# Attention value products in every unit, in place of two units' in every second one

## The edit

The value product of unit `u-1` is issued in every unit from 1 on, behind the transposed scores of unit `u`; only the last unit's is left for the end of the step. The wait for `qk_lo_ok`, which stands ahead of the first product into `pR`, moves from unit 10 to unit 9. The four buffers of `probs` (`UR = 4`), and everything that the other engines are told to do, stay as they are.

```diff
                     if todo:
                         scores(todo.pop(0))
-                    if on(bk) and u and u % 2 == 0:
-                        if u == 10 and on(f):
+                    if on(bk) and u:
+                        if u == 9 and on(f):
                             pe.wait_ge(qk_lo_ok, 3 * n(f))
-                        values(u - 2)
                         values(u - 1)
                     if u < 3 and on(f):
                         project(u)
...
                 if on(bk):
-                    values(UNITS - 2)
                     values(UNITS - 1)
```

## The program it belongs to

```python
h = patch_tokens(x, W, b, cls)                 # 16 x 50 x 192
h = concatenate([h, txt], axis=1)              # 16 x 178 x 192
h = h + attention(layernorm(h))                # 12 heads of 16, softmax(q k^T / 4 + 1) v, output projection
h = h + experts(layernorm(h))                  # 8 experts, top 2 of them per token, 192 -> 768 -> 192
...
attn = jnp.einsum('bhqd,bhkd->bhqk', q, k) + 1.0
attn = jax.nn.softmax(attn, axis=-1)
out = jnp.einsum('bhqk,bhkd->bhqd', attn, v)
```

## The kernel as it stood

| | |
|---|---|
| time of the profiled execution | 750.88 us |
| span | 749.1 us |
| TensorE matmul busy | 620.5 us (83%) |
| TensorE weight load busy | 519.7 us (69%) |
| VectorE busy | 408.0 us (54%) |
| ScalarE busy | 304.4 us (41%) |
| GpSimd busy | 303.2 us (40%) |
| granted TensorE clock, mean | 0.839 |
| value products (line 594): first and last start | 93.6 and 436.3 us |

### Its profile

The page is one execution under the profiler, slowest core; times in us unless marked ns, Lnnn a source line. Parts: engine busy times, 40 slices in busy tenths (PEclk is TensorE's granted clock), DMA queues, the critical chain, the costliest instruction groups (busy, mean ns, idle before and its releaser), DMA issues. The chain is left out here.

```text
span 749.1 us, 15380 instructions
## 1 busy us (share of the span) xinstructions
PE 620.5 (83%) x4518; PEld 519.7 (69%) x4519; DVE 408.0 (54%) x1174; ACT 304.4 (41%) x959; POOL 303.2 (40%) x422
## 2 busy tenths in 40 slices
PE   0844999599699989898998964379999999999991
PEld 0743867376477666676775654369999999999991
DVE  0352567247574857657486353325555555555551
ACT  1302256236344536345453431035555444444550
POOL 5012114205652847647364666403334333333332
PEclk9985699759675969669596685599999999999997
DMA  9322247637645776737666462212222223323321
GB/s 258 141 84 60 53 124 144 151 78 136 177 114 102 195 145 174 144 87 202 115 181 116 140 117 70 74 38 44 42 42 42 42 43 43 45 43 44 46 23 16
DMA packets 82057, 73.73 MB, mean 98 GB/s; under 512 B 17114, under 2 KB 74034, under 8 KB 81954
## 3 DMA queue, kind: packets, MB, share of 16 engines
q1 hardware_dynamic: 54072, 52.52, 26.1%
q0 software_dynamic: 26560, 19.80, 18.6%
q10 hardware_dynamic: 1376, 0.82, 0.5%
HBM read 45.42 MB, written 16.55 MB: 83 GB/s over the span
## 5 line engine op out<-in xcount | busy, mean ns | idle before, releaser
L838 ACT ACTIVATE probs<-pT 89x356 f32<-89x356 f32 x192 | 88.5, 463 | 180.0 <-PE pT L576 179.7
L1436 POOL DMA_INDIRECT out_rows<-work,gate_row x52 | 90.4, 1739 | 168.4 <-DMA out_rows<-work,gate_row 82.6
L1117 DVE TENSOR_REDUCE mx<-pS 89x2 f32<-89x356 f32 x192 | 96.4, 521 | 82.5 <-PE pS L562 80.1
L741 PE MATMUL pV<-experts,vboth 128*128 x624 | 111.7, 328 | 0.9 <-DVE work L1278 0.9
L562 PE MATMUL pS<-kdiag,qpack 96*89 96x356 f32 x192 | 81.0, 427 | 29.6 <-DMA kdiag<-qk_lo 20.9
L741 PEld LDWEIGHTS pV<-experts,vboth 128*128 128x128 f32 x624 | 101.0, 191 | 2.2 <-issue 1.2
L1270 DVE TENSOR_TENSOR vboth<-stage_s 128x384 f32<-128x384 f32 x104 | 58.1, 558 | 56.6 <-ACT stage_s L928 56.6
L576 PE MATMUL pT<-qpack,kdiag 98*89 98x178 f32 x384 | 75.9, 293 | 9.9 <-DMA qpack<-mT 9.1
L576 PEld LDWEIGHTS pT<-qpack,kdiag 98*89 98x89 f32 x384 | 66.9, 192 | 17.6 <-DMA qpack<-mT 10.8
L1352 POOL DMA_INDIRECT slots<-slot_rows,rowi x64 | 67.9, 1061 | 25.4 <-issue 23.1
L918 ACT COPY xn2T<-pX 128x128 f32<-128x128 f32 x52 | 13.9, 266 | 137.1 <-PE pX L715 137.1
(11 more groups left out here) (244 smaller groups left out, 1265.0 us busy)
## 6 DMA issues: line engine op xcount, KB each, us to landing
xs<-slots SPq DMA_DIRECT2D x52, 97.0 KB, 1.9
experts<-in_L_ffn_w_fast SPq DMA_DIRECT2D x8, 576.0 KB
experts<-in_L_ffn_h_fast POOLq DMA_DIRECT2D x8, 576.0 KB, 17.8
stage_s<-in_L_ffn_w_slow SPq DMA_DIRECT2D x8, 576.0 KB
qpack<-qk_hi SPq DMA_DIRECT2D x32, 133.5 KB
kdiag<-qk_hi SPq DMA_DIRECT2D x64, 66.8 KB
experts<-in_L_ffn_w_fast SPq DMA_DIRECT2D x8, 384.0 KB
stage_s<-in_L_ffn_w_slow SPq DMA_DIRECT2D x8, 384.0 KB
```

The source lines that it names most:

```text
L741: last = mm(pV[:, 0:C], hid[par][:, k * 128:(k + 1) * 128], experts[:, bass.ds(ew, 1), c0:c0 + C].rearrange("p a w -> p (a w)"), start=(k ...
L838: sc.activation(probs[:, u % UR].rearrange("p h t -> p (h t)"), pT[u % 2][0:HT, 0:2 * T], ACT.Exp).then_inc(ex_ok[u % UR], 1)
L1117: v.tensor_reduce(mx[:, :, pp, a], pS[u % 2][0:HT, 0:2 * T].rearrange("p (h t) -> p h t", h=2), AX.X, ALU.max).then_inc(mx_ok[u % UR], 1)
L1436: g.indirect_dma_start(out, bass.IndirectOffsetOnAxis(ap=gate_row[r][:, 1:2].bitcast(U32), axis=0), ygate[r % 2], None, compute_op=ALU.add ...
```

## A guess before measuring

TensorE was taken to set the pace in the 16 value-stage steps; four new visits a step add 14.7 us, some 6 us is hidden in pack waits, so about 9 us on 767 gives 776 us, range 766 to 786.

## Timing with the edit

Change in run time: +2.0%.

The changed kernel takes 771.63 us (median of 20 runs, 761.33 to 790.07), the kernel before 762.06 us (median of 20, 747.25 to 777.79). The ratio is 1.0204, 95% interval 1.0145 to 1.0264: some 2% slower, 11 to 20 us.

A forecast was written before the change was run, and what follows sets the result against it.

The forecast's parts named there:

- The direction and the mechanism: Value stage, 16 steps: TensorE sets the pace, no matmul is added, more turns between fp32r scores and fp32 values cost time.
- The size of a visit: TensorE's turn into the fp32 value products and back: about 0.23 us beside its work; 4 x 0.23 x 16 = 14.7 us.
- the new visit at unit 9: Value products beside fp32 transposes that already pay for the turn: not counted, so four of the added visits are new.
- The part hidden in waits: TensorE's step-start waits for two packs, 16.4 and 9.1 us: longer steps give transfers time, taking back some 6 us.
- the rival by which the transfers set the steps' length: Most steps: transfers set the length, nearly all turns are hidden, time 767 us; no chance of its own given.
- its own sum: Four new visits in 16 steps, 14.7 us, less some 6 us hidden in waits: net about 9 us on 767.
- The rival of a late exponential: Odd units: one value product may not cover the exponential at full clock; a few tenths of a us each, 785 us.
- no profit from buffers that come free sooner: Probability buffers freed a unit earlier: no gain, as ScalarE waits for scores and not for those buffers.

## Review

### Why the prediction was right, and where its terms were not

**The main cause.** The change makes TensorE go from the fp32r score products to the fp32 value products and back more often, and each visit (one group of value products in a row) has a fixed cost beside its work. A stretch of the same work (the value products of two units, two projections and the scores between) took 4.90 us with the two units in a row and 5.27 us with one at a time, at half clock (1.2 GHz); 2.68 and 2.98 us at full clock. Nothing waits in either. Four such visits are new in each of 16 steps, and a fifth, next to fp32 transposes, pays the group's tail of 0.15 us: 16 x (4 x 0.30 to 0.37 + 0.15) = 22 to 26 us gross. Between two profiles of the two kernels at like granted clock (0.74 and 0.75) the value stage grew from 359 to 377 us, and TensorE's busy time in it from 318 to 339 us: the visits' cost, less 3 us of idle time. Over the runs the change costs 11 to 20 us (ratio 1.0204, 1.0145 to 1.0264; medians 762.06 and 771.63 us), and 10 us at one and the same mean granted clock, an estimate from 92 listed runs. The other 5 us or so go with a lower clock (mean 0.825 over the changed kernel's 27 runs, 0.831 over 41 of the kernel before); whether the change lowers it is not shown, nor why the runs show less than the 22 to 26 us.

**The direction and the mechanism.** It was argued that TensorE sets the pace, that no work is added, and that what costs is the turn between the two kinds of matmul. The traces bear that out for the larger part of a visit. A 16-column fp32 product, put ahead of the scores in four units a step with everything else as before, cost 0.45 us each in the timeline; the same product read as fp32r cost 0.15 us. TensorE's busy time in the value stage was 347 us with the first and 323 us with the second, against 318 without either. The kernels' ratios, 1.0228 and 1.0202, don't part the two. The way out, some 0.09 us, was the same for both kinds, so that step, as far as the small product shows, belongs to the narrow product and not to the turn. With three value products in a row the kernel took 738.23 us beside 758.02; that schedule has fewer visits, but it also lets passes run side by side, so its gain is not a price of visits alone.

**The size of a visit: the step that failed first.** The prediction put 0.23 us on a visit and 14.7 us in all, where the traces show 0.30 to 0.37 us and 22 to 26. It took the way in (0.13) and the way out (0.10) from the rows and missed the tail inside each group: it saw groups of eight passes only, and 1.33 us for eight looked like work alone. Groups of four take 0.74 us, not 0.67. It also took the new visit at unit 9, next to the fp32 transposes, to be free, where this tail is paid as well.

**The part hidden in waits: the step that failed second.** Some 6 us were to come back because longer steps would give the transfers of queries, keys and maxima time. Those waits were 28.4 us before and 29.0 us after, in profiles of like clock; what shrank was the wait for the row maxima, 9.0 to 4.7 us, while some 2 us of waits for exponentials were new. This also rules out the rival by which the transfers set the steps' length and hide nearly all of the turns (767 us). What holds the transfers in the steps where TensorE waits for them was not taken apart.

**Luck in the number.** Both misses made the forecast too low: with the visits at their measured price and nothing hidden, its own sum gives 22 to 26 us more and not 9. That 776 us lay near the 771.63 measured owes something to luck. The 9 us were added to 767, the median of three runs, where twenty gave 762.06; and the runs show 10 to 15 us, less than the corrected sum.

**The rival of a late exponential.** It was given 785 us. TensorE waited 2.3 us in all for exponentials after the change, and with each value product a whole unit later this wait was 1.7 us and the kernel took 781.12 us beside 758.02: no gain, so it is not the cause. The prediction was right to expect no profit from buffers that come free sooner: ScalarE waited 196 us for scores in the changed kernel, and its waits name no value product.

**Chance.** The first two profiles, 749.1 and 784.9 us long, are 36 us apart, and more than a third of that is not the change's. The unchanged kernel profiled twice had a value stage of 344 and of 359 us, at granted clocks of 0.78 and 0.74: 154 and 184 us at half clock, for the same instructions. Runs of the unchanged kernel lay between 746.06 and 777.79 us.

### What to carry to other kernels

Where TensorE sets the pace, count how often its stream goes from one kind of matmul to the other (fp32r, fp32), and how many groups it has, not only the work: here a visit cost 0.30 to 0.37 us, half of a unit's value product or more. Work of the same kind belongs together as far as buffers allow; units that write different partition quarters are worth trying in one group, as with the group of three here. Before two profiles of a stage in which the clock changes are subtracted, set stretches of equal work at equal clock side by side, as they repeat to 0.01 us where whole runs differ by 4%.

### What the runs showed of the hardware

- **The turn.** At half clock, going from an fp32r product of 89 columns of weights to an fp32 one of 32 added 0.13 us; to an fp32r one of 32 it added nothing. The small product itself stood for 0.22 us as fp32, in two passes, and 0.06 us as fp32r, in one. The wide product behind it took 0.10 and 0.09 us longer, whatever the kind. The Trainium skill, "TensorEngine Tiling (Array Packing)", Key Properties, says that a change of tiling mode drains the engine; if the small fp32r product changed the mode, its two changes together with its 16 columns cost 0.15 us here.
- **Passes side by side.** Eight passes of value products took 1.33 us and twelve took 1.33 us as well, when the third unit's output lay in the other 64 partitions. The Trainium skill, "TensorE: Matmul & The Clock Gate", Part 3, says that matmuls on different 32-wide tiles of the array run at once, and that an output's block of 32 partitions names its column tile; the trace agrees. With all else that changed, that schedule saved 2.2% (ratio 0.9776), though TensorE then waited 5.4 us for exponentials ahead of value products, where the kernel before didn't wait.
- **The clock under a busy engine.** The granted clock stood at half over a stretch in which TensorE was busy for all of it. The kernel before, second profile, by stretches:

```profile
140.00:152.00 12.00, 3.23 (x18) 2.05 (x19) 1.79 (x6) 1.56 (x5) 2.73 (x8) 0.72 0.51 123
152.00:172.00 20.00, 20.00 (x102) 15.22 (x102) 10.27 (x24) 7.26 (x20) 1.81 (x3) 0.50 0.35 95
172.00:192.00 20.00, 18.36 (x160) 13.94 (x158) 15.87 (x57) 12.39 (x36) 10.16 (x22) 0.99 0.69 130
```

The clock fell from full to half in the first stretch, in which TensorE was busy for only 3.23 us of 12.00, at the start of a step. Then it was busy for 20.00 us of 20.00 at 0.50, and only then at 0.99, with 18.36 us busy, in which 160 records and not 102 were made. In the changed kernel's second profile six of the eight falls in the value stage stand in such idle time at a step's start, so a wait for the packs can be followed by more than 20 us at half clock; what brought the other two is not shown.
